# A vision tower with two expert layers: the second attention's work per pair divided anew between VectorE and ScalarE, two sets of transfers moved

**Profiler page.** How to read it: one execution, slowest core, us unless ns; L and a number is a source line. 1 busy time by engine, 2 the same in 40 slices (tenths; PEclk the granted TensorE clock), 3 DMA queues, 4 the chain that set the end, 5 groups by cost and what they waited for, 6 DMA issues and landing times. The chain is left out here.

```text
span 5482.8 us, 97563 instructions
## 1 busy us (share of the span) xinstructions
PE 4464.1 (81%) x38160; PEld 2977.7 (54%) x38160; DVE 3132.9 (57%) x8850; ACT 1596.9 (29%) x3262; POOL 1862.7 (34%) x1952
## 2 busy tenths in 40 slices
PE   3797888889888888888888798888599868786991
PEld 2454555545555555555545455554389846664881
DVE  1455555545555554555555555555344399996776
ACT  1232232223223222222323232222155422222440
POOL 1122222222222222222222312221245557777671
PEclk8878787877888877788977877787599988888995
DMA  7133121413312142221314222110055432211666
GB/s 184 16 77 76 27 71 27 91 25 75 76 27 71 27 91 46 56 74 27 75 23 91 67 36 73 27 25 8 12 168 165 144 114 74 66 46 39 192 199 215
DMA packets 248157, 414.79 MB, mean 76 GB/s; under 512 B 39852, under 2 KB 147262, under 8 KB 247678
## 3 DMA queue, kind: packets, MB, share of 16 engines
q1 hardware_dynamic: 193054, 337.64, 25.9%
q0 software_dynamic: 39168, 56.80, 3.3%
q10 hardware_dynamic: 15456, 13.76, 0.7%
HBM read 216.74 MB, written 191.24 MB: 74 GB/s over the span
## 5 line engine op out<-in xcount | busy, mean ns | idle before, releaser
L779 ACT ACTIVATE shared<-ps 99x396 f32<-99x396 f32 (+1 forms) x1472 | 661.8, 500 | 1498.1 <-PE ps L618 859.6
L1073 POOL TENSOR_TENSOR rs<-eps,neg_half 99x4 f32<-99x4 f32 (+1 forms) x224 | 371.4, 1658 | 1864.7 <-DVE eps L876 1863.6
L936 DVE TENSOR_REDUCE mp<-ps 99x4 f32<-99x788 f32 x512 | 468.6, 970 | 125.4 <-PE ps L618 123.9
L1230 POOL DMA_INDIRECT done_rows<-m_o,m_to_row x456 | 440.9, 967 | 288.5 <-DVE m_o L1399 167.4
L1287 PEld LDWEIGHTS ps<-m_wt,m_g 128*128 128x128 f32 x2736 | 370.3, 191 | 46.0 <-DVE m_g L1391 10.8
L1287 PE MATMUL ps<-m_wt,m_g 128*128 128x128 f32 x2736 | 378.8, 275 | 0.7 <-DVE m_g L1391 0.6
L618 PE MATMUL ps<-kst,qst 64*99 64x198 f32 x2048 | 254.9, 367 | 144.7 <-DVE mp L936 96.5
L661 PE MATMUL ps<-shared,vp 99*32 99x198 f32 (+1 forms) x4096 | 347.5, 419 | 17.7 <-ACT shared L779 17.6
L1012 DVE TENSOR_TENSOR shared<-ps,w_decay 99x396 f32<-99x396 f32 (+1 forms) x512 | 211.0, 461 | 254.0 <-PE ps L750 253.5
L305 POOL DMA_INDIRECT slot_rows<-xn_row,slot x256 | 254.9, 996 | 216.7 <-DVE slot L299 146.9
L618 PE MATMUL ps<-qst,kst 64*99 64x198 f32 x2048 | 316.9, 349 | 14.2 <-ACT shared L779 10.1
(11 more groups left out here) (271 smaller groups left out, 9081.4 us busy)
## 6 DMA issues: line engine op xcount, KB each, us to landing
slot_rows<-blank SPq DMA_DIRECT2D x240, 412.5 KB
img<-x_dram SPq DMA_DIRECT2D x192, 196.0 KB
img<-x_dram SPq DMA_DIRECT2D x192, 189.0 KB
m_wt<-WM_dram SPq DMA_DIRECT2D x57, 578.0 KB
m_xrow<-slot_rows SPq DMA_DIRECT2D x114, 264.0 KB, 3.9
m_wt<-WM_dram SPq DMA_DIRECT2D x57, 450.0 KB, 3.5
b_back<-done_rows SPq DMA_DIRECT2D x64, 198.0 KB
c_back<-done_rows SPq DMA_DIRECT2D x64, 198.0 KB
```

The costliest lines, as they stand in the source:

```text
L779: act.activation(dst, src, func, bias=bias, scale=scale).then_inc(done, 1)
L936: dve.tensor_reduce(m, ps[0:C, at:at + 2, 0:2 * TP].rearrange("p n (h t) -> p n h t", h=2)[:, :, :, 0:T], AX.X, ALU.max, negate=True).then ...
L1073: pool.tensor_tensor(lane.rs[:, 0:4 * groups], lane.eps[:, 0:4 * groups], neg_half[:, 0:4 * groups], ALU.pow).then_inc(lane.rsqrt, 1)
L1230: pool.indirect_dma_start(done_rows, bass.IndirectOffsetOnAxis(ap=to_row[:, j, c:c + 1], axis=0), o[:, j % OUT_RING, c, :], None)\
```

**Old kernel.**

| stage | from, us | VectorE busy | GpSimd busy | TensorE busy | DMA share |
|---|---|---|---|---|---|
| setup, ahead of the first body | 0 to 65 | | | | |
| second attention, 4600 to 4650 | about 4384 to 5061 | 46.69 of 50 | 38.07 of 50 | 41.61 of 50 | 0.21 |
| second experts, 5200 to 5300 | about 5070 to 5381 | 76.15 of 100 | 75.67 of 100 | 99.92 of 100 | 0.64 |
| last sum, 5400 to 5450 | 5381 to 5483 | 36.29 of 50 | 0 | 0 | 0.77 |

**Task.**

```python
h = vit(x)                                  # 64 images, 197 tokens of 128, 2 blocks
h = h + retention(_layernorm(h))
h = h + _L0_ffn_ref(_layernorm(h), ...)     # 8 experts, the best 2 per token
h = h + _L1_attn_ref(_layernorm(h), ...)    # the "second attention"
h = h + _L1_ffn_ref(_layernorm(h), ...)     # 8 experts, the best 2 per token
...
def _L0_ffn_ref(x, ...):
    xn = layer_norm(x, ln_g, ln_b)
    top_p, top_i = jax.lax.top_k(softmax(xn @ Wg), 2)
    combined = sum of conf * expert(xn)     # conf = top_p / top_p.sum
    return layer_norm(x + combined, out_g, out_b)
def _L1_attn_ref(x, ...):
    embs = relu(x @ We1 + be1) @ We2 + be2
    K, Q = split(relu(x @ Wk1 + bk1) @ Wk2 + bk2)
    return softmax(Q @ K.T) @ embs
```

**Change tried.**

`combine` scales the experts' rows on ScalarE (8 activations of 99x128), and VectorE adds them in two operations of 99x512. The two layer norms that VectorE applied in 4 operations each are applied by ScalarE with a scale and a bias; VectorE computes the bias (-mean times reciprocal deviation) on 99x4. The confidences are written where they are kept, without a copy. The list of steps has another period and other offsets. The first blank rows are written by the transfers of the tower's first body instead of by setup, and each later body writes the ones that the body before it wrote. The base rows of the last sum (32 transfers) are loaded by ScalarE's queue at the start of the second experts into a buffer that stays.

```diff
-PERIOD = 22
+PERIOD = 32.6
 ATTENTION_STEPS = (
-    (-72, ("fetch",)), (2, ("shift",)), (11, ("combine",)), (69, ("norm", 0, 0)), (80, ("residual", 0)), (91, ("residual", 1)),
-    (105, ("norm", 1, 0)), (123.5, ("norm", 1, 1)), (144.3, ("turn", 0)), (148, ("att_in", 0)), (149.3, ("att_in", 1)),
-    (152.8, ("att_in", 2)), (153, ("att_in", 3)), (161.5, ("att_kq",)), (164.4, ("att_v",)), (169.7, ("att_max", 0)),
-    (176.4, ("att_max", 1)), (184.6, ("att_out", 0)), (193.4, ("att_out", 1)), (209.2, ("norm", 2, 0)), (212, ("norm", 2, 1)),
-    (219.5, ("turn", 1)), (223.2, ("route", 0)), (233, ("route", 1)), (233.1, ("send",)))
+    (-20.7, ("fetch",)), (123.3, ("shift",)), (151.4, ("combine",)), (170.0, ("norm", 0, 0)), (238.2, ("residual", 0)),
+    (238.3, ("residual", 1)), (248.9, ("norm", 1, 0)), (260.3, ("norm", 1, 1)), (282.3, ("turn", 0)),
+    (291.9, ("att_in", 0)), (309.2, ("att_in", 1)), (310.7, ("att_in", 2)), (310.8, ("att_in", 3)), (315.8, ("att_kq",)),
+    (324.4, ("att_v",)), (333.4, ("att_max", 0)), (343.3, ("att_max", 1)), (347.7, ("att_out", 0)),
+    (369.2, ("att_out", 1)), (376.4, ("norm", 2, 0)), (389.8, ("norm", 2, 1)), (407.6, ("turn", 1)),
+    (408.6, ("route", 0)), (421.3, ("route", 1)), (424.9, ("send",)))
...
-            dve.tensor_scalar(p.conf[:, :, 0], p.gap_t[:, :], -0.5, 0.5, ALU.mult, ALU.add).then_inc(p.conf_done, 1)
-            dve.tensor_scalar(p.conf[:, :, 1], p.gap_t[:, :], 0.5, 0.5, ALU.mult, ALU.add).then_inc(p.conf_done, 1)
-            dve.wait_ge(p.conf_done, 2 * t + 2)
-            dve.tensor_copy(conf_all[:, bass.ts(pair, 8)], p.conf[:, :, :].rearrange("p c k -> p (c k)"))
+            conf = conf_all[:, bass.ts(pair, 8)].rearrange("p (c k) -> p c k", k=2)
+            dve.tensor_scalar(conf[:, :, 0], p.gap_t[:, :], -0.5, 0.5, ALU.mult, ALU.add)
+            dve.tensor_scalar(conf[:, :, 1], p.gap_t[:, :], 0.5, 0.5, ALU.mult, ALU.add)
...
-                    blank_rows(act, 0)
                     for m in range(2):
                         act.dma_start(slot_groups[m][GROUPS:, :], blank[:, 0:ROW_GROUP, :].rearrange("p r d -> p (r d)"))\
                             .then_inc(blanked, 16)
-                    act.wait_ge(blanked, 16 * (2 * EXPERTS + 2))
...
-            body(TURNS["first"], ((0, 1), (0,)), (None, None), (2, 1), 1)
+            body(TURNS["first"], ((0, 1), (0,)), (None, None), (2, 1), 0)
             with nc.Fori(0, PAIRS // 2 - 2) as i:
-                body(TURNS["loop"], both, (2 * i, 2 * i + 1), (2 * i + 4, 2 * i + 3), i + 2)
-            body(TURNS["loop"], both, (PAIRS - 4, PAIRS - 3), (None, PAIRS - 1))
+                body(TURNS["loop"], both, (2 * i, 2 * i + 1), (2 * i + 4, 2 * i + 3), i + 1)
+            body(TURNS["loop"], both, (PAIRS - 4, PAIRS - 3), (None, PAIRS - 1), BODIES - 1)
...
+                        if m:
+                            for p in range(PAIRS):
+                                act.dma_start(h2_all[:, p, :], h2_rows[rows_of(p), :]).then_inc(h2_in, 16)
...
+                a.off = [sbb(f"off{k}_{n}", [C, 4]) for n in range(2)]
...
+                            sp.wait_ge(joined, 2 * (p - WAYS + 1))
...
+                        if n == 0 and p >= WAYS:
+                            pe.wait_ge(x_kept[1], p - WAYS + 1)
...
+                    def combine(p):
+
+                        a = slots[p % WAYS]
+                        act.wait_ge(loaded[p % WAYS], 64 * (p // WAYS + 1))
+                        for e in range(2):
+                            for c in range(4):
+                                at = 8 * p + 2 * c + e
+                                part = act.activation(a.back[:, e, c, :], a.back[:, e, c, :], ACT.Identity,
+                                                      scale=conf_all[:, at:at + 1])
+                            part.then_inc(shared_out, 1)
+
+                    def norm(p, n, part):
+                        a = slots[p % WAYS]
+                        if part == 0:
+                            return
+                        act.wait_ge(offset[n - 1], p + 1)
+                        if n == 1 and p >= WAYS:
+                            act.wait_ge(x_turn[0], p - WAYS + 1)
+                        if n == 2 and p >= WAYS:
+                            act.wait_ge(sent[p % WAYS], 128 * (p // WAYS))
+                        for c in range(4):
+                            keep((a.q_row, a.z_row)[n - 1][:, c, 0:D], (a.h1, a.h2)[n - 1][:, c, :], x_done[n - 1],
+                                 bias=a.off[n - 1][:, c:c + 1], scale=a.rs[n][:, c:c + 1])
...
-                        dve.wait_ge(loaded[p % WAYS], 64 * (p // WAYS + 1))
                         for e in range(2):
-                            for c in range(4):
-                                if e:
-                                    dve.wait_ge(joined, 8 * p + c + 1)
-                                at = 8 * p + 2 * c + e
-                                dve.scalar_tensor_tensor(out=a.sc[:, c, :], in0=a.back[:, e, c, :], scalar=conf_all[:, at:at + 1],
-                                                         in1=(a.s, a.sc)[e][:, c, :], op0=ALU.mult, op1=ALU.add)\
-                                    .then_inc(joined, 1)
+                            dve.wait_ge(shared_out, 2 * p + e + 1)
+                            if e:
+                                dve.wait_ge(joined, 2 * p + 1)
+                            dve.tensor_tensor(a.sc[:, :, :], (a.s, a.sc)[e][:, :, :], a.back[:, e, :, :], ALU.add)\
+                                .then_inc(joined, 1)
...
                         dve.wait_ge(rs_done[n], p + 1)
-                        if n == 1 and p >= WAYS:
-                            dve.wait_ge(x_turn[0], p - WAYS + 1)
-                        if n == 2 and p >= WAYS:
-                            dve.wait_ge(sent[p % WAYS], 128 * (p // WAYS))
-                        for c in range(4):
-                            dve.tensor_scalar((a.q_row, a.z_row)[n - 1][:, c, 0:D], src[:, c, :], a.mv[n][:, c, 0:1], a.rs[n][:, c:c + 1],
-                                              ALU.subtract, ALU.mult).then_inc(x_done[n - 1], 1)
+                        dve.scalar_tensor_tensor(out=a.off[n - 1][:, :], in0=a.mv[n][:, :, 0], scalar=-1.0, in1=a.rs[n][:, :],
+                                                 op0=ALU.mult, op1=ALU.mult).then_inc(offset[n - 1], 1)
...
+                            dve.wait_ge(x_done[0], 4 * (p - WAYS + 1))
...
+                            dve.wait_ge(x_done[1], 4 * (p - WAYS + 1))
...
+                            dve.wait_ge(x_done[1], 4 * (p + 1))
...
+        h2_all = sb("h2_all", [C, PAIRS, 4 * D])
+        h2_in = ctx.enter_context(nc.semaphore("h2_in"))
         mixture(1)
...
-            back, h = sbc("back", [C, SLOTS, 2, 4, D]), sbc("h", [C, SLOTS, 4, D])
+            back = sbc("back", [C, SLOTS, 2, 4, D])
...
-                        sp.dma_start(h[:, s, :, :].rearrange("p c d -> p (c d)"), h2_rows[rows_of(p), :]).then_inc(loaded[s], 16)
...
-                        dve.wait_ge(loaded[s], 48 * (turn + 1))
+                        if p == 0:
+                            dve.wait_ge(h2_in, 16 * PAIRS)
+                        dve.wait_ge(loaded[s], 32 * (turn + 1))
                         for c in range(4):
                             dve.scalar_tensor_tensor(out=half[:, s, c, :], in0=back[:, s, 0, c, :],
-                                                     scalar=conf_all[:, 8 * p + 2 * c:8 * p + 2 * c + 1], in1=h[:, s, c, :],
+                                                     scalar=conf_all[:, 8 * p + 2 * c:8 * p + 2 * c + 1], in1=h2_all[:, p, c * D:(c + 1) * D],
```

More of the change, by code:

```diff
@@ L164, in picker_buffers @@
     p.i8f, p.gap, p.gap_t = sb("i8f", [C, 4, 2]), sb("gap", [C, 4]), sb("gap_t", [C, 4])
-    p.conf = sb("conf", [C, 4, 2])
     p.hot, p.place = sb("hot", [C, 4, 2, EXPERTS]), sb("place", [C, 4, 2, EXPERTS])
@@ L174, in picker_semaphores @@
     first = [sem(n) for n in ("lg_mm", "lg_kept", "top_done", "gap_done", "idx_done", "idx_f")]
-    middle = [sem(n) for n in ("gap_tanh", "conf_done", "hot_done", "both_done", "counted", "rank_mm")]
+    middle = [sem(n) for n in ("gap_tanh", "hot_done", "both_done", "counted", "rank_mm")]
     last = [sem(n) for n in ("rank_done", "placed", "summed", "slot_done", "carried")]
@@ L178, in picker_semaphores @@
         p.lg_mm, p.lg_kept, p.top_done, p.gap_done, p.idx_done, p.idx_f = first
-        p.gap_tanh, p.conf_done, p.hot_done, p.both_done, p.counted, p.rank_mm = middle
+        p.gap_tanh, p.hot_done, p.both_done, p.counted, p.rank_mm = middle
         p.rank_done, p.placed, p.summed, p.slot_done, p.carried = last
@@ L445, in _ @@
                             .then_inc(blanked, 16)
-                    act.wait_ge(blanked, 16 * (2 * EXPERTS + 2))
+                    act.wait_ge(blanked, 16 * 2)
                 @block.gpsimd
@@ L1456, in tower @@
             loaded, kept_rows, sent = ([sem(f"{n}{k}") for k in range(WAYS)] for n in ("loaded", "kept_rows", "sent"))
```

(19 more changed lines are left out.)

**Effect.** Change in run time: -1.4%.

The changed kernel takes 5411.43 us (median of 4 runs, 5408.55 to 5416.83) beside 5486.45 us for the kernel before in the same comparison (5479.01 to 5494.68). The ratio is 0.9864, 95% interval 0.9847 to 0.9881: faster by 1.4%. The profiled execution has a span of 5407.4 us, before 5482.8.

The account below looks back on a forecast made before the run. The prediction took VectorE to bound the second attention before and GpSimd after, at 18.3 us a pair. Gains of 60 (second attention), 15 (start) and 12 us (last sum, net) made 87 us, so 5401 us, range 5370 to 5432.

Parts of the forecast that it names:

- a sum of 87 us: Whole kernel: 60 us from the second attention, 15 from the start, net 12 from last sum and second experts.
- The division takes VectorE off the limit: Second attention: VectorE loses some 5.4 us a pair; GpSimd becomes the limit, with a new period of 18.3 us.
- the 17 that the forecast gave it: Second attention: TensorE needs under 17 us a pair, so it stays below the limit.
- the two additions and the two tiny products: Second attention: work added to VectorE, additions estimated at 0.6 us each, about 1.5 us a pair in all.
- this term, 60 us: Second attention: about 30 steady periods, 2.2 us less each, 65 us, counted as 60 for filling and draining.
- a danger: New step order, four buffer sets: engines wait for each other, period 22 us, 5510 us; slower given 0.03.
- VectorE sets the pace: Second attention before the change: VectorE busy 46.7 of 50 us; GpSimd idles 2.28 us per 20.49 waiting for it.
- The start, 15 us: Start: without blank writes ahead of them, the first body's matmuls begin sooner and images land earlier; 15 us gained.
- the blank writes inside them hide: Later tower bodies: the blank writes moved inside them hide.
- The last sum, 20 us less with 8 given back: Last sum loses one of four transfers a pair, 20 us less; second experts' start gives back 8; net 12.
- the floor of 73: Last sum: VectorE, busy 36.3 of 50 us, puts the floor near 73 us of about 100.

**Why the prediction was right, and where a step of it missed.**

The forecast was 5401 us, 5370 to 5432, from a sum of 87 us; measured were 5411.43 us, 75 us less than before. The main cause is the second attention, whose stage went from 682.7 to 617.3 us: VectorE has less work a pair, and the new list of steps lets the other engines use that, so that the period, the time from one pair to the next, fell from 20.1 to 17.7 us on average. Neither the new division nor the new list does this alone.

- **The division takes VectorE off the limit.** The forecast held that VectorE loses 5.4 us of work a pair and GpSimd, with some 18.3 us a pair, becomes the limit. The mechanism came out so. Here are ten periods of the kernel before and ten of the changed one (busy us of PE, PEld, DVE, ACT, POOL, then clock, DMA share, GB/s), with what GpSimd waited for in each (us in total, times, longest):

```profile
4616.27:4821.07 204.80, 162.85 (x871) 124.55 (x870) 192.91 (x871) 56.33 (x110) 153.20 (x171) 0.83 0.23 71
4576.32:4753.73 177.41, 153.82 (x893) 117.37 (x893) 148.35 (x736) 110.12 (x274) 150.79 (x170) 0.92 0.26 80
```

```profile
POOL b_rs L1761 <- DVE b_eps L1666: 22.6, 10, 2.3
```

```profile
POOL slot_rows L304 <- issue: 22.7, 77, 0.3
POOL slot_rows L304 <- ACT b_z_row L1599: 1.3, 3, 0.9
```

  VectorE went from 19.3 of 20.5 us a pair to 14.8 of 17.7. GpSimd's wait for VectorE is gone; its work and the fixed gaps ahead of its scatters fill 17.3 of 17.7 us. ScalarE has 11.0 us a pair, as forecast, and TensorE 15.4, under the 17 that the forecast gave it. VectorE lost 4.5 us and not 5.4: the two additions and the two tiny products that it gained take 2.6 us a pair, not 1.5. The additions take 0.70 us instead of the 0.6 that was estimated, and a product of 99x4 takes 0.62 us on average.
- **The size of this term, 60 us, was right in part by luck.** The forecast took 30 steady periods at 2.2 us each, and 5 us off for filling and draining. Measured were 65.4 us from other parts: only the first 21 of the 31 intervals are steady, and they gave 50.9 us, 2.4 each; the last ten gave 0.8; and filling did not cost but gave 13.7, by an earlier first scatter.
- **What was missed: the order.** The forecast knew the new order of steps only as a danger. It is as much a part of the cause as the division. With the new division in the old order the stage took 696.9 us, 14 more than before, and the kernel 5501 us; with the new order and the old division it took 664.6 us, 18 less than before, and the kernel 5468 us; with both, 65.4 less. The division alone leaves every engine waiting for another (VectorE busy 309 of 400 us, GpSimd 272): VectorE's sums wait for ScalarE's scaling 34 us of the 400, ScalarE's norms for VectorE's bias 53, and GpSimd's powers for VectorE's variance 62. I take it that the old list has those steps too close. The order alone runs into VectorE, full at 389.6 of 400.
- **"VectorE sets the pace" was half of it.** The forecast read GpSimd's 2.28 us of idle time in the period as GpSimd waiting for a full VectorE. One more addition of 1.03 us per pair on GpSimd in the kernel before should then have vanished in that time; it lengthened the stage by 30.7 us, as it did in the changed kernel (30.1), and GpSimd still waited 2.1 us a pair. So before the change each of the two engines held the other up. Part of VectorE's busy time were tiny copies that waited for GpSimd's additions and powers. The groups of the second attention's stretch from 4450 to 4850 in the kernel before show them, and beside them the second join of the experts' rows (count, busy us, mean ns):

```profile
L1650 DVE SCALAR_TENSOR_TENSOR b_sc<-b_back,conf_all,b_sc 99x128 f32<-99x128 f32 x80 | 35.9, 505 | 0.0
...
L273 DVE COPY b_z_row<-b_i8f 99x4 f32<-99x4 f32 x19 | 24.1, 1271 | 0.7
...
L282 DVE COPY conf_all<-b_conf 99x8 f32<-99x8 f32 x19 | 12.2, 643 | 0.7
```

  With the old division and the new order:

```profile
L1651 DVE SCALAR_TENSOR_TENSOR b_sc<-b_back,conf_all,b_sc 99x128 f32<-99x128 f32 x84 | 66.2, 847 | 0.0
...
L274 DVE COPY b_z_row<-b_i8f 99x4 f32<-99x4 f32 x20 | 4.2, 211 | 0.7
...
L283 DVE COPY conf_all<-b_conf 99x8 f32<-99x8 f32 x20 | 3.4, 172 | 0.7
```

  The copies take 1.5 us less a pair (1060 + 471 ns), but four joins take 1.4 us more (342 ns each): the waits moved for the most part from one row to another. In one period four of these joins last from 4613.07 to 4616.22 while GpSimd's two additions run from 4613.25 to 4615.81. In the changed kernel the second copy and these joins don't exist, and the first copy takes 224 ns. The page "SBUF — State Buffer" of the Trainium skill, section "Who interferes with whom", states that a VectorE copy in a 2-port mode and a GpSimd operation exclude each other for a whole instruction; the rows of the copies agree, with 1271 ns beside 211 for the same copy.

  What the order gives by itself is seen over ten periods of that kernel, beside the ten of the kernel before above:

```profile
4618.48:4810.71 192.23, 156.53 (x868) 116.36 (x867) 186.94 (x871) 58.47 (x110) 143.42 (x171) 0.91 0.25 76
```

  The period fell by 1.3 us, from 20.5 to 19.2. Half of it is VectorE's busy time, 18.7 instead of 19.3 us a pair; the other half is time in which VectorE was idle, 0.5 instead of 1.2 us, for it no longer waits 0.7 us a pair for TensorE's products.
- **The start, 15 us.** Setup fell from 65.1 to 44.5 us, by 20.6 and not 15, but the first body took 6.1 us longer, so that it ended at 242.1 instead of 256.6 us: 14.5 less. The later bodies took 3713.4 us and 3712.6 before: the blank writes inside them hide, as forecast. The first body took 197.3 to 199.0 us in the five kernels with the new start and 191.5, 192.0 and 197.6 in the three with the old one, so whether the new start is what makes it longer stays open.
- **The last sum, 20 us less with 8 given back, was the mis-sized term.** The last sum lost 22.7 us, as forecast within 3, and took 78.8, near the floor of 73 that the forecast read from VectorE's load (VectorE is busy 48.2 of 50 us there now). But the second experts took 26.1 us longer, three times the 8. With the loads put back into the last sum, the two stages together took 423.3 us instead of 421.9: the move is worth nothing that is seen. The forecast priced 6.5 MB that share the queues, but not that ScalarE, which issues the 32 loads in 26.8 us, must make the first tile's copy and makes it 20 us late. Issued by GpSimd, idle at that time, the same loads cost 11 us less (332.5 instead of 343.1). The other 11 to 15 us stayed; the first tiles' weights landed later in that run (10.9 us after their issue instead of 6.4), which fits transfers in front of them, but no run shows the two costs apart.

So the sum of 87 us missed by 12. The price of the moved loads is more than that (15 us: 12 gained in the forecast and 3.4 lost in the measurement, for the two stages at the end); the attention's extra 5 us went the other way, and the start and the stages between took the rest.

**What to carry to other kernels.**

When engines walk one static list of steps, a new division of work and a new order are one change: test them crossed, since here each alone gave +14 and -18 us and both gave -65. Before reading an engine's busy share as its load, look for tiny operations with means of many times their shortest: here they were waits for another engine, and a new order moved most of that waiting to other rows instead of ending it. Count the steady periods in the trace: here they were 21 of 31. Transfers moved ahead in time cost twice where they go, in bytes in front of what is needed first and in the instruction stream that issues them: here the stage was 11 us shorter when an engine with nothing due issued them. Whether another place than the stage's start is cheaper was not tried.

**What the runs showed of the hardware that was not expected.**

A tiny VectorE copy can last over more than one GpSimd operation, as if it waited for both. In the kernel before, a copy of 99x4, 0.21 us elsewhere, took 1.99 us, from 4606.94 to 4608.93, until the second of two GpSimd operations had ended:

```profile
4606.94 1.99 DVE L273 COPY b_z_row<-b_i8f 99x4 f32<-99x4 f32 x1
```

```profile
4606.60 1.05 POOL L1761 TENSOR_TENSOR b_rs<-b_eps,neg_half 99x4 f32<-99x4 f32 x1
4607.63 1.26 POOL L1753 TENSOR_TENSOR b_hb<-b_h,b_w_out_b 99x512 f32<-99x512 f32 x1
4608.85 1.36 POOL L1761 TENSOR_TENSOR b_rs<-b_eps,neg_half 99x4 f32<-99x4 f32 x1
```

It did not get in between the first and the second; it ended as the second did. The third took 1.36 us where the first took 1.05. With one addition more in GpSimd's row, a copy of 99x8 lasted 2.87 us.

Issuing transfers back to back is not cheap for the issuer: ScalarE's 32 loads of 198 KB took 0.29 us for the shortest, 0.56 for the median and 4.0 us for the longest, 26.8 us together, while the DMA engines moved about 250 to 320 GB/s.
